# Twelve router tiles in three batches on column quarters, and eight buffers for the output bases

**Profiler page.** One profiled execution on the slowest core, in us unless ns is written; L12 is line 12 of the kernel. 1 busy time (PEld: TensorE's weight loads), 2 busy tenths in 40 slices (PEclk: granted clock), 3 DMA queues, 4 the chain that ended last, 5 costly groups with the idle time before them and its releaser, 6 DMA issues.

```text
span 348.1 us, 10988 instructions
## 1 busy us (share of the span) xinstructions
PE 325.5 (94%) x4025; PEld 299.8 (86%) x4025; DVE 173.2 (50%) x523; ACT 155.8 (45%) x475; POOL 175.7 (50%) x250
## 2 busy tenths in 40 slices
PE   8799999999999999999899996499999999999990
PEld 7588788888888889999799995499999999999980
DVE  4476789888888864545334750412032221122351
ACT  1022334544444478688556333034655555555110
POOL 3577999998788855642310177300033333333333
PEclk9999999999999999999999999599999999999997
DMA  7835567999857211110000089572688899912001
GB/s 268 299 114 144 157 199 239 281 225 264 233 165 247 58 49 54 52 40 2 2 2 0 3 241 311 181 168 74 189 212 225 227 253 239 228 22 25 4 8 15
DMA packets 38878, 49.79 MB, mean 143 GB/s; under 512 B 9261, under 2 KB 30522, under 8 KB 38826
## 3 DMA queue, kind: packets, MB, share of 16 engines
q1 hardware_dynamic: 34297, 43.68, 42.5%
q0 software_dynamic: 4528, 5.41, 8.1%
HBM read 40.12 MB, written 9.67 MB: 143 GB/s over the span
## 4 chain that ended last, share of the span: by engine, by line
PE 78%; SPq 5%; DVE 5%; DMA 4%; issue 3%; DVEq 1%; ACT 1%; POOLq 1%; POOL 0%
PE up_banks L672 8%; PE conv_bank L545 8%; PE conv_bank L689 6%; PE score_banks L689 5%; PE up_banks L680 5%; PE qk_bank L689 5%; PE score_banks L620 4%; PE vo_bank L638 4%; PE score_banks L672 4%; PE up_banks L689 3%; PE turn_bank L555 3%; PE turn_bank L573 2%; PE qk_bank L594 2%; PE qk_bank L595 2%; PE conv_bank L650 2%
## 5 line engine op out<-in xcount | busy, mean ns | idle before, releaser
L1490 POOL DMA_INDIRECT out<-ARENA,SLOT_ROWS x22 | 34.1, 1548 | 88.5 <-DVE ARENA L1360 49.2
L925 ACT ACTIVATE HT<-up_banks,B1T 128x128 f32<-128x128 f32 x108 | 29.8, 375 | 43.9 <-PE up_banks L680 43.9
L545 PE MATMUL conv_bank<-ARENA 128*128 128x192 f32 x216 | 38.7, 329 | 2.8 <-DMA ARENA<-in_patches 2.1
L689 PE MATMUL score_banks<-W,HT 128*128 128x192 f32 x156 | 30.5, 349 | 8.2 <-DVE QK L1126 7.9
L545 PEld LDWEIGHTS conv_bank<-ARENA 128*128 128x128 f32 x216 | 34.8, 190 | 3.7 <-DMA ARENA<-in_patches 3.5
L1435 POOL TENSOR_TENSOR ARENA<-ARENA,R 128x768 f32<-128x768 f32 x16 | 23.9, 1495 | 23.6 <-DVE R L1072 23.1
L689 PEld LDWEIGHTS score_banks<-W,HT 128*128 128x128 f32 x156 | 26.8, 201 | 9.6 <-issue 8.6
L1480 POOL DMA_INDIRECT packed_tokens<-XN,SLOT x18 | 17.9, 992 | 23.6 <-DVE SLOT L1223 18.5
L1423 POOL TENSOR_TENSOR ARENA<-QK,GM 128x432 f32<-128x432 f32 x32 | 29.1, 930 | 0.1
L672 PE MATMUL up_banks<-XN2T,W 128*128 128x128 f32 x216 | 27.8, 280 | 0.0
L672 PEld LDWEIGHTS up_banks<-XN2T,W 128*128 128x128 f32 x216 | 27.2, 197 | 0.0
(11 more groups left out here) (229 smaller groups left out, 781.7 us busy)
## 6 DMA issues: line engine op xcount, KB each, us to landing
ARENA<-in_patches SPq DMA_DIRECT2D x18, 384.0 KB, 4.2
ARENA<-in_w SPq DMA_DIRECT2D x18, 384.0 KB, 3.2
ARENA<-v_rows SPq DMA_DIRECT2D x96, 54.0 KB
W<-in_w SPq DMA_DIRECT2D x9, 576.0 KB, 4.9
ARENA<-in_w_rest SPq DMA_DIRECT2D x36, 96.0 KB, 3.5
packed_tokens<-ZERO POOLq DMA_DIRECT2D x1, 2134.0 KB
ARENA<-packed_tokens SPq DMA_DIRECT2D x22, 97.0 KB, 3.4
v_rows<-ARENA SPq DMA_DIRECT2D x18, 96.0 KB, 2.5
```

Source lines behind the costliest of these rows:

```text
L545: last = pe.matmul(conv_bank[:, 0:D], PT[t % 2][:, c * P:c * P + P], CW[:, c * D:c * D + D], start=c == 0, stop=c == KC - 1)
L689: last = pe.matmul(to[:, 0:D], h[:, c * P:c * P + P], W2[:, bass.ds((expert * FC + c) * D, D)], start=c == 0, stop=c == FC - 1)
L925: last = act.activation(h[:, to:to + P], half(banks, g)[:, c * P:c * P + P], ACT.Gelu, bias=b1[:, bias:bias + 1])
L1490: pool.indirect_dma_start(out, bass.IndirectOffsetOnAxis(ap=SLOT_ROWS[:, 2 * n + 1:2 * n + 2].bitcast(I32), axis=0), YR[n % RING], None, b ...
```

**Starting point.**

- median of 3 runs: 349.55 us (348.91 to 351.6)
- the profiled execution, its own time: 349.92 us
- its span: 348.1 us
- TensorE busy: 325.5 us (94%), 4025 matmuls
- VectorE, ScalarE, GpSimd busy: 50%, 45%, 50%
- mean granted clock of TensorE: 0.979
- mean HBM traffic: 143 GB/s
- chain that ended last: TensorE 78%, SyncE's queue 5%, VectorE 5%, DMA 4%

**Reference program.**

```python
h = tok(x)                               # patches @ conv_w + bias + position
h = h + attn(layernorm(h))               # 12 heads of 16, softmax over the queries, + its own input
xt = layernorm(h)
route_prob = softmax(xt @ Ws + bs)       # 9 experts
p = max(route_prob); routes = argmax(route_prob)
hid = gelu(xt @ W1[e] + b1[e])           # for every expert e, 192 -> 768
out_e = hid @ W2[e] + b2[e]              # 768 -> 192
final = where(routes == 0, common, p * sel + (1 - p) * common)   # common = out_0, sel = out_routes
return h + final
```

**Modification.** The bases get eight buffers in place of four, with a semaphore for each. SyncE's four early loads of weights for the split groups, which stood in a row ahead of the stores of the first twelve bases, are spread: one behind every fourth store, the fourth behind the weights of groups 2 and 3.
The router of tiles 0 to 11 is done by fours, in steps 13, 17 and 21. The router matrix, padded with zeros to 32 columns, is now the weights, one column quarter of the array for each tile, and the transposed activations of 128 columns move: eight products a batch. Their result, logits by tokens, is copied to SBUF by ScalarE, transposed by TensorE a step later, and added to the bias by VectorE in one operation for four tiles. Tiles 12 to 17 go the old way; 12 and 13 both in step 23.

```diff
@@ -68,7 +68,16 @@
 
 WO_PLACE = {t: (t + WO_AT, 0) for t in range(TILES)} | {16: (23, 1), 17: (24, 0)}
 XN2_PLACE = {t: (t + XN2_AT, 0) for t in range(TILES)} | {16: (24, 1), 17: (25, 0)}
+
+
+BATCH = 4
+BATCHES = 3
+BATCHED = BATCH * BATCHES
+QUARTER = P // 4
+BATCH_AT = {k: BATCH * k + BATCH - 1 + ROUTE_AT for k in range(BATCHES)}
 ROUTE_PLACE = {t: (t + ROUTE_AT, 0) for t in range(TILES)} | {15: (24, 1), 16: (25, 0), 17: (25, 1)}
+ROUTE_PLACE |= {12: (23, 0), 13: (23, 1)}
+ROUTE_PLACE |= {t: (BATCH_AT[t // BATCH] + 1, 0) for t in range(BATCHED)}
 
 LATE_ROWS = [t for t, at in WO_PLACE.items() if at >= (LATE_AT, 0)]
 RANKS_AT = 26
...
@@ -77,6 +86,7 @@
 ZERO_AT = 9
 RING = 4
 ROWS_RING = 8
+BASES = 8
 TE = TILES * EXPERTS
 POS_TABLE_SIDE = 32
 
...
@@ -163,7 +173,9 @@
         QK = sb("QK", 4 * TOKENS)
         CST = sb("CST", NCONST)
         WO = sb("WO", 2 * D)
-        WR = sb("WR", 2 * EXPERTS)
+        WR = sb("WR", 2 * QUARTER)
+
+        LT = sb("LT", P)
         BS = sb("BS", EXPERTS)
         NEGHALF = sb("NEGHALF", 2)
         LOG = sb("LOG", TE)
...
@@ -212,7 +224,7 @@
         XTF = [cut(2 * P) for _ in range(RING)]
         XF = [cut(ROW) for _ in range(ROWS_RING)]
         YR = [cut(D) for _ in range(RING)]
-        BASE = [cut(D) for _ in range(4)]
+        BASE = [cut(D) for _ in range(BASES)]
         HTR = HT + [cut(DFF) for _ in range(2)]
         HB = [cut(DFF) for _ in range(2)]
 
...
@@ -441,7 +455,7 @@
                     sp.dma_start(WO[b * DB:b * DB + TW, c * D:(c + 1) * D], w_o[t * TW:(t + 1) * TW]).then_inc(mixer_w_in, 16)
                 sp.dma_start(WO[OROWS:OROWS + 1, D:2 * D], w_o[D:D + 1]).then_inc(mixer_w_in, 16)
                 sp.dma_start(WR[:, 0:EXPERTS], w_router[0:P]).then_inc(mixer_w_in, 16)
-                sp.dma_start(WR[0:DB, EXPERTS:2 * EXPERTS], w_router[P:D]).then_inc(mixer_w_in, 16)
+                sp.dma_start(WR[0:DB, QUARTER:QUARTER + EXPERTS], w_router[P:D]).then_inc(mixer_w_in, 16)
                 sp.dma_start(BS[:], w_router[D:D + 1].to_broadcast([P, EXPERTS])).then_inc(mixer_w_in, 16)
                 sp.dma_start(IDS[:], ids).then_inc(mixer_w_in, 16)
                 sp.dma_start(B1[0:EXPERTS * FC, :], w1_rest[DB:DB + 1, :].rearrange("o (n p) -> (o n) p", p=P)).then_inc(b1_in, 16)
...
@@ -469,7 +483,7 @@
 
             def store_base(t):
                 sp.wait_ge(base_ready, t + 1)
-                sp.dma_start(out[t * P:t * P + P], BASE[t % 4]).then_inc(out_stored[t % 4], 16)
+                sp.dma_start(out[t * P:t * P + P], BASE[t % BASES]).then_inc(out_stored[t % BASES], 16)
 
             def load_group(n):
                 if n >= ROWS_RING:
...
@@ -495,13 +509,14 @@
             for n in range(2):
                 load_group_up(n)
 
-            for n in range(WHOLE, WHOLE + 2):
-                for h in range(2):
-                    load_half_up(n, h)
+            early = [(n, h) for n in range(WHOLE, WHOLE + 2) for h in range(2)]
             for t in range(BASES_FIRST):
                 store_base(t)
+                if t % 4 == 3:
+                    load_half_up(*early.pop(0))
             for n in range(2, RING):
                 load_group_up(n)
+            load_half_up(*early.pop(0))
             sp.wait_ge(scattered, 16 * TILES)
             for n in range(2):
                 load_group(n)
...
@@ -606,6 +621,8 @@
                     pe.wait_ge(s_shifted, q)
                 if placed_before(ROUTE_PLACE, q + SCORE_AT, 1):
                     pe.wait_ge(log_copied, placed_before(ROUTE_PLACE, q + SCORE_AT, 1))
+                if q + SCORE_AT >= BATCH_AT[0]:
+                    pe.wait_ge(batch_copied, len([k for k, at in BATCH_AT.items() if at <= q + SCORE_AT]))
 
                 keys = DB if q == 0 else KW
                 for c in range(2):
...
@@ -662,7 +679,30 @@
                 x = xn2_turned(t)
                 to = logits_of(t)
                 pe.matmul(to, x[:, 0:P], WR[:, 0:EXPERTS], start=True, stop=False)
-                pe.matmul(to, x[0:DB, P:2 * P], WR[0:DB, EXPERTS:2 * EXPERTS], start=False, stop=True).then_inc(router_done, 1)
+                pe.matmul(to, x[0:DB, P:2 * P], WR[0:DB, QUARTER:QUARTER + EXPERTS], start=False, stop=True).then_inc(router_done, 1)
+
+            def batch_bank():
+                return half(score_banks, 0)[:, LOG_COL:LOG_COL + P]
+
+            def route_batch(k):
+
+                pe.wait_ge(taken, TURNED["y", BATCH * k + BATCH - 1])
+                if done_by(BATCH_AT[k] - 1, SCORE_AT, FOURS):
+                    pe.wait_ge(s_shifted, done_by(BATCH_AT[k] - 1, SCORE_AT, FOURS))
+                if k >= 1:
+                    pe.wait_ge(log_copied, BATCH * k)
+                for part in range(2):
+                    rows = P if part == 0 else DB
+                    for i in range(BATCH):
+                        last = pe.matmul(batch_bank()[i * QUARTER:(i + 1) * QUARTER], WR[0:rows, part * QUARTER:(part + 1) * QUARTER],
+                                         xn2_turned(BATCH * k + i)[0:rows, part * P:(part + 1) * P], start=part == 0, stop=part == 1)
+                last.then_inc(batch_done, 1)
+
+            def turn_batch(k):
+                pe.wait_ge(batch_copied, k + 1)
+                if done_by(BATCH_AT[k], SCORE_AT, FOURS):
+                    pe.wait_ge(s_shifted, done_by(BATCH_AT[k], SCORE_AT, FOURS))
+                pe.transpose(batch_bank(), LT[:, :], ident).then_inc(router_done, BATCH)
 
             def up_wide(n, x, w, banks, guard):
                 for c in range(FC):
...
@@ -748,7 +788,12 @@
                     conv(kc)
                 if kd is not None:
                     common_down(kd)
-                if kr is not None:
+                for k, at in BATCH_AT.items():
+                    if s == at:
+                        route_batch(k)
+                    elif s == at + 1:
+                        turn_batch(k)
+                if kr is not None and kr >= BATCHED:
                     route(kr)
                 if kx is not None:
                     transpose_xn(kx)
...
@@ -931,6 +976,10 @@
                 act.activation(xn2_row(t)[:, 0:D], H[:, t * D:(t + 1) * D], ACT.Identity, bias=SHIFT2[t % 2][:, 0:1],
                                scale=RSH2[t % 2][:, 0:1]).then_inc(xn2_ready, 1)
 
+            def copy_batch(k):
+                act.wait_ge(batch_done, k + 1)
+                act.activation(LT[:, :], half(score_banks, 0)[:, LOG_COL:LOG_COL + P], ACT.Copy).then_inc(batch_copied, 1)
+
             for s in range(STEPS):
                 kx, kp, kq = (at_step(s, a, TILES) for a in (XT_AT, PROJECT_AT, QKT_AT))
                 ks, kv = at_step(s, SCORE_AT, FOURS), at_step(s, WEIGH_AT, FOURS)
...
@@ -942,6 +991,9 @@
                     act.activation(RT[:, 3 * TE:4 * TE], RT[:, 2 * TE:3 * TE], ACT.Exp).then_inc(log_exp, 1)
                 if s >= LATE_AT and ky is not None:
                     copy_xn2(ky)
+                for k, at in BATCH_AT.items():
+                    if s == at:
+                        copy_batch(k)
                 if kx is not None:
                     copy_xt(kx)
                 if kp is not None:
...
@@ -998,7 +1050,7 @@
                 dve.memset(QKN[par][:, P + OROWS:P + OROWS + 1], 1.0).then_inc(cleared, 1)
                 dve.memset(QKN[par][:, P + OROWS + 1:4 * P], 0.0).then_inc(cleared, 1)
                 dve.memset(VS[par][:, :], 0.0).then_inc(cleared, 1)
-            for t in (GAIN, WO):
+            for t in (GAIN, WO, WR):
                 dve.memset(t[:, :], 0.0).then_inc(cleared, 1)
             dve.wait_ge(cleared, CLEARED)
             dve.wait_ge(h_set, 1)
...
@@ -1111,9 +1163,16 @@
                 dve.wait_ge(h2_rstd, t + 1)
                 norm(xn2_row(t)[:, 0:D], H[:, t * D:(t + 1) * D], MVH2[t % 2], RSH2[t % 2][:, 0:1]).then_inc(xn2_late, 1)
 
+            def copy_batch_logits(k):
+                if k == 0:
+                    dve.wait_ge(mixer_w_in, 16 * 9)
+                t = BATCH * k
+                dve.wait_ge(router_done, t + BATCH)
+                turned_logits = half(score_banks, 0)[:, LOG_COL:LOG_COL + P].rearrange("p (t e) -> p t e", e=QUARTER)[:, :, 0:EXPERTS]
+                dve.tensor_tensor(LOG[:, t * EXPERTS:(t + BATCH) * EXPERTS].rearrange("p (t e) -> p t e", e=EXPERTS), turned_logits,
+                                  BS[:, :].unsqueeze(1).to_broadcast([P, BATCH, EXPERTS]), ALU.add).then_inc(log_copied, BATCH)
+
             def copy_logits(t):
-                if t == 0:
-                    dve.wait_ge(mixer_w_in, 16 * 9)
                 dve.wait_ge(router_done, t + 1)
                 dve.tensor_tensor(LOG[:, t * EXPERTS:(t + 1) * EXPERTS], logits_of(t), BS[:, :],
                                   ALU.add).then_inc(log_copied, 1)
...
@@ -1260,9 +1319,9 @@
                 dve.tensor_copy(B1R[n % RING][:, :], B1T[:, bass.ds(expert * FC, FC)]).then_inc(b1_copied, 1)
 
             def base(t):
-                if t >= 4:
```

(24 more changed lines are left out.)

**After the run.** Run time went down by 3.1%.

| | before | after |
|---|---|---|
| median | 350.05 us (348.91 to 351.6, 4 runs) | 339.07 us (338.67 to 340.34, 4 runs) |
| ratio, 95% interval | | 0.969 (0.964 to 0.974) |
| the profiled execution, its own time | 349.92 us | 340.34 us |
| its span | 348.1 us | 338.1 us |
| TensorE busy | 325.5 us, 4025 matmuls | 320.6 us, 4028 matmuls |

The kernel is 11.0 us faster; 12.6 us was forecast, from 349.55 down to 337.0 us. Medians further down stand beside 349.65 or 349.80 us for the kernel before, measured on the chips of those runs. One execution of the run with four buffers and the new order (341.2 us) is left out of that run's ratio, and stays in its median and range.

The account below looks back on a forecast made before the run. The prediction took the kernel, where the change acts, to be bound by TensorE save for one hole. Its terms summed as 349.55 - 10.6 - 2.5 + 0.5 = 337.0 us, between 333.5 and 341.0.

Parts of the forecast that it names:

- The hole: TensorE from 214 to 222 us: 7.7 us idle and about 2.9 us at lower clock both go, together 10.6 us.
- The router: TensorE's chain: three batches replace 0.44 us a tile, 5.3 us for twelve; at most 1.0 us a batch, saving 2.5 us.
- The giving back: Packed rows of group 0: TensorE wants them near 229.5 us, SyncE reaches them near 225.5; 0.5 us allowed as loss.
- The strongest way to the other side: Hole only moves to packed rows, quarter products cost over 0.44 us a tile: about 351 us; no chance of its own.

**Why the prediction was right, and where it was off.**

The prediction said 337.0 us, the sum of three terms: 10.6 us for the hole in TensorE, 2.5 us for the router, 0.5 us given back. Measured were 339.07 us, 11.0 us less than before, where 12.6 us less was forecast. The direction and the mechanism of the main term were right. The two others had the wrong size, and their errors partly cancelled, so that the total came this close is in part luck: as the traces have them, the terms are 10.7, 4.1 and 4.6 us, together 10.2 us, and the spans of the two traces differ by 10.0.

The hole. The step was: VectorE stands in the bases because the first store of a base leaves only behind four expert loads, TensorE stands behind VectorE and then runs at a lower clock, and the change removes all of it. That held. TensorE stood for 7.9 us before, and the passes behind it cost 2.8 us more than at full clock; after the change it is busy for 8.00 of the 8.00 us from 214 to 222. The main cause of the gain is that the stores of the bases get out ahead of the early expert loads. With the router's part of the change alone the kernel took 345.07 us; with the new order of the loads added, but still four buffers, 338.17 us: 6.9 us by the medians, 7.7 by the ratios to the kernel before (0.987 and 0.965). The prediction gave the order and the eight buffers the credit together. The runs part them: the buffers added nothing that could be measured to the new order (339.07 against 338.17 us, the intervals of the two ratios overlap), and with the old order they bring 4.7 us of the same gain (340.42 us), since bases 4 to 7 then need no store to have landed.

The router. The step was that a batch costs at most 1.0 us on TensorE, so that the batches save 2.3 us or more, taken as 2.5. Ahead of the scatter they saved 4.1 us in the trace, and alone 4.6 us of the time. The sum had two faults. It priced a product of 128 columns like a transposition of 128 columns, 0.11 us, but such a product is two passes (the common expert's six products of 128 columns stand as twelve in the chain and take 1.34 us), so eight in a row at that pace would have taken 16 x 0.11 = 1.8 us. They took 0.71 us, 0.044 us a pass, 2.5 times as fast. That the column quarters overlap is the likely reason: narrow weights by themselves don't show it, as a transposition with weights of 64 columns takes 0.11 us like one with 128; the same products in one and the same quarter were not run. The overlap is then not a bonus, as the prediction had it, but what the gain rests on: one after another at 0.11 us a pass, the products would by this estimate have cost as much as the four router tiles they replace (4 x 0.44 = 1.8 us). And it missed 0.15 us in three steps of four, as the transposition behind a router tile took 0.26 us, and 0.11 us where there is no router in the step.
The Trainium skill (TensorEngine Tiling (Array Packing), Key Properties) says that different tiles of the array can run their weight loads and matmuls in parallel. The trace agrees, with the factor of 2.5 for four quarters beside it.

The giving back. The step was that SyncE reaches the packed rows near 225.5 us, that TensorE wants them near 229.5, and that 0.5 us covers it. This is the step that failed. It left the router's own term out of the 229.5 us (240.22 less the 10.6 us of the hole), and put no time on the scatter's writes and none on the clock behind a wait. TensorE wanted the rows at 225.4 us. SyncE had its loads out at 223.1 us and then waited until 223.95 for the scatter: its last call had started at 216.93 us, but its writes were seen only 7.02 us later, while the DMA engines were 0.93 busy. The rows took 4.45 us more. So 1.5 us were left between asking and wanting, where 4.0 us was forecast. TensorE stood for 3.0 us and ran the next twelve passes in 3.53 us in place of 1.95: 4.6 us in that execution, not 0.5.

That SyncE's loads hold the scatter's writes up is shown: with three of them moved behind the rows of the first four groups, the scatter was seen done after 3.64 us and TensorE didn't stand at those rows. That did not make the kernel faster (341.63 us), since the rows of groups 4 and 5 then came too late; with those moved up as well it took 341.09 us, and stood for the weights of groups 4 and 5.
The Trainium skill (DMA: Bandwidth & Descriptors, Queues, rings and completion order) says that a semaphore increment is a strongly ordered write, which lands only behind every earlier write of that DMA engine, across its queues. By that rule the scatter's last increment waits for weights that were queued ahead of it; the 7.02 us with them and 3.64 us without agree with it. No run here tells this from the mere want of bandwidth.

That the router was faster than forecast is not by itself the cause, since the scatter comes earlier with it as TensorE does: with all tiles routed the old way and the rest of the change kept, TensorE wanted the rows 8.5 us after the last scatter call, as in the kernel after. Yet the writes were seen after 5.33 us there and the wait was 1.2 us; why is open. That kernel took 341.54 us, so the batches give 2.5 us on top of the rest, less than their 4.1, as this wait is longer with them.

The strongest way to the other side, that the hole only moves and costs as much as before (351 us), came true in kind: a hole at the packed rows. It was 3.0 us long, not 8.

**What to carry to other kernels.**

When one queue issues both small stores that free a buffer and large loads that nobody needs yet, the order on that queue can be worth as much as twice the buffers: here 6.9 us with four buffers, where eight buffers in the old order gave 4.7 us. Removing a stall moves the engine up to the next transfer, and every term of the forecast moves it: work out when it will want what comes next, and when that transfer can be issued and land, with the DMA engines as full as the change makes them. Count the passes of a product from the chain before pricing it by another operation of the same width.

**What the runs showed of the hardware that was not expected.**

- A scatter's writes were seen late while weights were loading beside it: 7.02 us after its last call began in the kernel after, 5.33 us with the old router, 3.64 and 3.98 us in the two runs with three loads moved behind the rows. The length of the call itself was 0.97 us in all.
- A short wait of TensorE need not cost it the clock. Behind 3.0 us of waiting the clock was 0.59; with four buffers, behind 1.4 us, it was 1.00, as this stretch of that run shows:

```profile
226.00:230.00 4.00, 3.70 (x26) 3.40 (x27) 1.10 (x3) 1.99 (x9) 0.00 (x0) 1.00 0.57 149
```

- Weights of 32 columns and 128 moving columns in four column quarters took 0.044 us a pass, against 0.11 us for the full array: 2.5 times as fast, not four times. Why not four was not tried.
